# A graph-attention and expert kernel: one of eight mask conversions per batch moved from VectorE to ScalarE

## The edit

The mask with number 3 of each batch from the second on is made by ScalarE: a relu of the integer piece into the mask buffer, a wait until that is written, and a sign of the mask buffer in place. In ScalarE's order it stands behind the last logarithm of a batch and ahead of the next eviction, for the second batch ahead of everything in the batches. Waits on masks count the two makers apart.

```diff
+AQ = 3
+        def masked(eng, n):
+            b, q = n // NP, n % NP
+            if b >= 1 and q == AQ:
+                eng.wait_ge(s_mka, b)
+            else:
+                eng.wait_ge(s_mask, n + 1 - max(0, b - 1) - (b >= 1 and q > AQ))
...
             for n in range(RAWS, AHEAD):
-                sp.wait_ge(s_mask, n - RAWS + 1)
+                masked(sp, n - RAWS)
                 sp.dma_start(raw[:, n % RAWS, :], piece(n)).then_inc(s_adj[n % RAWS], 16)
...
                 if first == 0:
-                    pe.wait_ge(s_mask, NP * b + GB * (h + 1))
+                    if h == 0:
+                        pe.wait_ge(s_mka, b)
+                        pe.wait_ge(s_mask, NP + (NP - 1) * (b - 1) + AQ)
+                    else:
+                        pe.wait_ge(s_mask, NP + (NP - 1) * b)
...
+            def act_mask(b):
+                n = NP * b + AQ
+                act.wait_ge(s_adj[n % RAWS], 16 * (n // RAWS + 1))
+                act.wait_ge(s_at, 2 * b - 1)
+                act.activation(mask[:, AQ, :], raw[:, n % RAWS, :], ACT.Relu).then_inc(s_mks, 1)
+                act.wait_ge(s_mks, b)
+                act.activation(mask[:, AQ, :], mask[:, AQ, :], ACT.Sign).then_inc(s_mka, 1)
+
+            act_mask(1)
+
             def batch(c):
...
                 log_roots(c)
                 log_theta(c)
+                if c + 2 < NB:
+                    act_mask(c + 2)
...
                     place(c - 3)
-                if b < NB - 1:
-                    make_mask(b + 1, 3)
                 if c >= 1:
                     variance(c - 1)
...
-            for q in range(GB):
+            for q in range(AQ):
                 make_mask(1, q)
```

More of the change, by code:

```diff
@@ L255, in gnn_moe_kernel @@
         s_mask = sem("mask_ready")
+        s_mka = sem("act_mask_ready")
+        s_mks = sem("act_mask_first_pass")
         s_at = sem("halves_done")
@@ L371, in _ @@
                 for n in range(AHEAD, PIECES):
-                    sp.wait_ge(s_mask, n - RAWS + 1)
+                    masked(sp, n - RAWS)
                     sp.dma_start(raw[:, n % RAWS, :], piece(n)).then_inc(s_adj[n % RAWS], 16)
-            sp.wait_ge(s_mask, PIECES - 2)
+            masked(sp, PIECES - 3)
+            masked(sp, PIECES - NP + AQ)
             sp.dma_start(w1, w1_in).then_inc(s_w, 16)
-            sp.wait_ge(s_mask, PIECES)
+            masked(sp, PIECES - 1)
             sp.dma_start(w2, w2_in).then_inc(s_w, 16)
```

## The computation

```python
x = x + gnn(layernorm(x), adj)        # x: 4096 x 128, adj: 4096 x 4096 int32
x = x + moe(layernorm(x))             # 8 experts, 2 per row

# in gnn:
e = h @ a_att[:F_] + (h @ a_att[F_:]).T
att = jnp.where(adj > 0, e, MASK_FILL)
att = jax.nn.softmax(att, axis=1)
h_prime = att @ h
emb = jax.nn.elu(h_prime)
emb = proj(emb, c)
out = expmap0(jax.nn.sigmoid(logmap0(emb, c)), c)
```

## Baseline

| | |
|---|---|
| time, median of 3 | 451.72 us (451.69 to 451.93) |
| profiled execution: its time, its span | 451.93 us, 450.2 us |
| VectorE busy | 296.5 us (66%) |
| ScalarE busy | 247.4 us (55%) |
| TensorE matmuls busy | 339.4 us (75%) |
| mask comparisons on VectorE | 64, mean 1,220 ns, 77.2 us |
| attention matmuls of the batches after the first | 448, mean 415 ns, 115.1 us |
| granted TensorE clock, 75 to 110, 110 to 145, 145 to 180 us | 0.95, 0.95, 0.87 |
| moved by DMA in the same stretches | 422, 397, 374 GB/s |

### One profiled run, no edit

How to read it: one execution, slowest core, us unless ns; L and a number is a source line. 1 busy time by engine, 2 the same in 40 slices (tenths; PEclk the granted TensorE clock), 3 DMA queues, 4 the chain that set the end, 5 groups by cost and what they waited for, 6 DMA issues and landing times.

```text
span 450.2 us, 9336 instructions
## 1 busy us (share of the span) xinstructions
PE 339.4 (75%) x2213; PEld 297.7 (66%) x2213; DVE 296.5 (66%) x1225; ACT 247.4 (55%) x877; POOL 172.5 (38%) x243
## 2 busy tenths in 40 slices
PE   0824999999799797989930330799999999999700
PEld 0722777787677685868730220799999999999700
DVE  0698865677768877696757868166666666666344
ACT  1352714548574756629466010488787878888600
POOL 4000000000000736437377566066566667666700
PEclk9975999989989897898955555699999999999955
DMA  4999979999999999858411113122222222222179
GB/s 91 395 419 424 406 290 421 424 419 421 420 413 354 361 371 388 317 195 317 164 53 41 36 43 96 47 61 73 65 78 63 71 66 70 70 70 72 42 268 297
DMA packets 34497, 97.82 MB, mean 217 GB/s; under 512 B 5922, under 2 KB 20512, under 8 KB 26016
## 3 DMA queue, kind: packets, MB, share of 16 engines
q1 hardware_dynamic: 29968, 87.94, 52.4%
q0 software_dynamic: 4496, 9.52, 6.0%
HBM read 85.29 MB, written 12.14 MB: 216 GB/s over the span
## 4 chain that ended last, share of the span: by engine, by line
PE 56%; DVE 17%; ACT 9%; issue 5%; DMA 5%; POOL 3%; SPq 2%; POOLq 0%; DVEq 0%
PE ps L649 15%; PE ps L658 14%; PE ps L542 11%; DVE mask L951 4%; PE ps L554 3%; POOL disp L473 3%; PE ps L565 2%; PE ps L513 2%; PE ps L564 2%; PE ps L640 2%; DMA vraw<-in_w_gcn 2%; DMA yplane<-planes 1%; PE ps L500 1%; PE ps L586 1%; ACT te L788 1%
## 5 line engine op out<-in xcount | busy, mean ns | idle before, releaser
L542 PE MATMUL ps<-mask,g 128*128 128x512 f32 x448 | 115.1, 415 | 10.5 <-DVE mask L951 10.5
L542 PEld LDWEIGHTS ps<-mask,g 128*128 128x128 f32 x448 | 88.0, 200 | 31.4 <-DVE mask L951 12.6
L458 POOL TENSOR_TENSOR still<-nhalf 128x1 f32<-128x1 f32 x80 | 21.3, 266 | 223.4 <-DVE slot L1285 176.0
L873 ACT ACTIVATE hT<-ps,b1c 128x128 f32<-128x128 f32 x288 | 81.8, 375 | 2.7 <-PE ps L649 2.7
L951 DVE TENSOR_SCALAR mask<-raw 128x2048 fp32r<-128x2048 int32 x64 | 77.2, 1220 | 4.7 <-PE ps L554 2.3
L473 POOL DMA_INDIRECT disp<-xrow,slot x64 | 72.3, 1130 | 18.3 <-issue 18.3
L649 PE MATMUL ps<-xsT,w1c 128*128 128x128 f32 x576 | 79.2, 282 | 0.0
L481 POOL DMA_INDIRECT planes<-ys,yid x72 | 72.3, 1004 | 11.8 <-issue 11.4
L658 PE MATMUL ps<-w2c,hT 128*128 128x128 f32 x576 | 75.8, 275 | 0.0
L649 PEld LDWEIGHTS ps<-xsT,w1c 128*128 128x128 f32 x576 | 72.5, 198 | 0.4
L658 PEld LDWEIGHTS ps<-w2c,hT 128*128 128x128 f32 x576 | 70.0, 192 | 0.0
(11 more groups left out here) (221 smaller groups left out, 500.7 us busy)
## 6 DMA issues: line engine op xcount, KB each, us to landing
raw<-in_adjT SPq DMA_DIRECT2D x64, 1024.0 KB, 8.7
xs<-disp SPq DMA_DIRECT2D x72, 65.0 KB
w<-in_w SPq DMA_DIRECT2D x2, 2048.0 KB, 10.1
yplane<-planes SPq DMA_DIRECT2D x16, 256.0 KB, 5.2
x<-in_x_rows SPq DMA_DIRECT2D x4, 512.0 KB, 8.8
xT<-in_xT SPq DMA_DIRECT2D x4, 512.0 KB, 9.2
out<-x SPq DMA_DIRECT2D x8, 256.0 KB, 5.5
planes<-ys,yid POOLq DMA_INDIRECT x72
```

The costliest lines, as they stand in the source:

```text
L542: m = mmul(ps[par][:], g[:, k, HALF * h + a, :], edges[:, a], start=(h == 0 and a == 0 and k == 0), stop=(h == 1 and a == HALF - 1 and k = ...
L873: m = act.activation(hT[:, j % 4, k * P:(k + 1) * P], ps[j % 4][:, k * P:(k + 1) * P], ACT.Gelu, bias=b1c[:, j % 4, k:k + 1])
```

## A guess before measuring

The prediction took the kernel, where the change acts, to be bound by a once-a-batch loop through VectorE and ScalarE. Its sum was 451.7 - 6.1 + 1.3 = 446.9 us; it predicted 446.7 us, range 442.5 to 451.0.

## Measured

Change in run time: -1.4%.

The changed kernel took 445.34 us (median of 6, 445.08 to 448.36); the kernel before took 452.11 us beside it (median of 6). The ratio is 0.9859, with a 95% interval of 0.9838 to 0.9881, so by the ratio 6.4 us of 452 are gone (the two medians are 6.8 us apart). The profiled execution of the changed kernel took 448.36 us (span 446.5 us), 3 us over its median; a second profile, among the experiments, had 446.49 us (span 444.7 us).

What follows compares the result with a forecast made beforehand.

Steps and rivals of the forecast that it cites:

- 5 x 1.22 us: VectorE ahead of the variance step: taking the fourth comparison off the VectorE-ScalarE loop saves 6.1 us over five batches.
- TensorE would start on the third mask: Start of a later batch on TensorE: the passes end near 145.4 us, the third mask is not ready before 145.98.
- The two passes fit: ScalarE after a batch's last logarithm: 1.9 us a pass, 4.1 us both with hand-over, inside 4.93 us of idle time.
- The added 1.3 us for the first batches: First batches, where TensorE doesn't wait for masks: passes end after TensorE would have started, costing about 1.3 us once.
- The clock, for which nothing was counted: TensorE's granted clock, 0.87 in 145 to 180 us: smaller gaps may keep it somewhat higher; counted as nothing.
- The strongest rival: ScalarE's passes take about 8 us, delaying eviction and deviation: six turns 0.7 us longer, about 456 us; slower had chance 0.10.

## Afterwards

### Why the prediction was right

The prediction was 446.7 us (its sum came to 446.9), between 442.5 and 451.0; the kernel took 445.34 us against 452.11 us. The forecast gain of 5 us compares with 6.4 us by the ratio.

- **Main cause: VectorE's 1.22 us in a loop that all later batches pass.** The prediction read in the chain of waits that VectorE's fourth comparison lay on the path in five batches, ahead of the variance step that ScalarE waits for, and took off 5 x 1.22 us. This held, though in two of the five (from 171.5 and 197.9 us) the chain went from the mask on to TensorE and not to the variance step. From one load of the sigmoid's table on ScalarE to the next, the later batches took 24.0 to 24.2 us before and 22.9 to 23.0 us after, in two profiles of each kernel, wherever no stretch of TensorE at its lower clock made them longer. With an operation of 1.22 us put at the old place on VectorE, everything else as changed, the batches were back at 24.17 to 24.24 us, with no piece of TensorE on their chain of waits, and the kernel at 449.69 us.
- **What the prediction left out: a second loop, through TensorE.** It said that TensorE would start on the third mask, and gave that no part in the gain. But VectorE can't write the first mask of the next batch before TensorE is through the first half of this one, and TensorE starts when its last mask is made. With the kernel before altered only so that the fourth comparison came behind the variance step, this loop took 24.9 us in its shortest turn, and the kernel 465.73 us. In the kernel before it was shorter by the 1.40 us that the variance step takes ahead of the mask there, about 23.5 us (an estimate), 0.6 us under the 24.1 us of the other loop. With TensorE's start held until the variance step was done, and VectorE relieved, batches took 23.7 to 23.9 us and the kernel 449.46 us; that hold is 0.54 us longer than the old wait for the mask, which again gives about 23.4 us (an estimate). About 1.1 to 1.4 us of this loop are TensorE at its lower clock: 16 attention products took 4.8 to 5.1 us in these two runs, and 3.69 us at 2.4 GHz. By these estimates, relieving VectorE with TensorE's start left late would have brought a batch some 0.6 us, about half of what it got. The change does both, since ScalarE makes the mask while VectorE makes the third: 1.4% of the time, against 0.6% for either half alone.
- **The two passes fit, as priced.** One pass was estimated at 1.9 us and both at 4.1 us; they took 1.90 and 1.92 us, 3.85 us together, for integer as for float input. ScalarE had waited about 4.9 us for TensorE at that place. The Trainium skill, "ScalarE: Activation LUTs", section "What ACT_TABLE_LOAD costs", gives 186 ns plus 0.833 ns a column for an activation with immediate scale and bias; for 2,048 columns that is 1.89 us, by an estimate from that page, and the trace agrees with 1.90 to 1.92 us.
- **The added 1.3 us for the first batches did not come.** The prediction let the passes end after TensorE would have started there. In the first profile the pairs for the third and fourth batch ended at 81.74 and 101.25 us, and the evictions behind them started at 82.95 and 102.46 us, after ScalarE had stood idle for 1.21 us each time. In the second profile the piece of the fourth batch came late, its pair ended at 102.48 us and TensorE waited 0.89 us for it; the table load behind it came at 103.99 us, no later than the 104.06 us of the first profile. With the sign pass left out altogether the ratio to the kernel before was 0.9867, not better than 0.9859 with it.
- **The clock, for which nothing was counted, worked both ways.** Both profiles of the kernel before have one batch of 26.4 us, 2.3 us over its neighbours, where TensorE stood 2.47 or 1.76 us for the fourth mask and within 2 us of its restart worked at 1.2 GHz. Neither profile of the changed kernel has such a batch. But both have one of 24.2 to 24.3 us, 1.3 us over the undisturbed ones: TensorE, no longer held at the start of a batch, now comes early to the small products that count the rows for the experts, waits there (2.69 and 3.03 us) and falls to the lower clock. The first profile has another of 24.0 us, behind a wait of 2.08 us for VectorE's third mask. The tail behind the last attention products is 1.6 to 1.8 us longer too; 0.9 to 1.1 us of that are the last small products with the evicted sums, as the chain of waits shows (start us, us, what), here first of the kernel before and then of the changed one, the last ten of these products and, behind the dots, a reciprocal on VectorE:

```profile
223.77 0.41 PE ps L565 x2
224.19 0.42 PE ps L564 x2
224.60 0.41 PE ps L565 x2
225.02 0.42 PE ps L564 x2
225.44 0.69 PE ps L565 x2
...
239.48 0.24 DVE bt L921
```

```profile
217.92 0.58 PE ps L581 x2
218.50 0.73 PE ps L580 x2
219.23 0.72 PE ps L581 x2
219.95 0.73 PE ps L580 x2
220.69 0.72 PE ps L581 x2
...
234.70 1.02 DVE bt L949
```

The other 0.7 us are in that reciprocal, which stands on the chain for 1.02 us instead of 0.24. It ended at 235.69 us, and GpSimd's fill of a buffer, 0.98 us long, ran beside it until 235.66 us; the second profile has the same pair (234.51 and 234.48 us). In the kernel before the fill started only behind the tail (240.72 us). That VectorE stood because of the fill is read from these times; no run tested it.

- **The sum.** Between the second profiles of both kernels, the first load of the table comes 1.8 us earlier, the four batches behind it take 6.1 us less, the fifth 0.1 us less, and the tail 1.6 us more: 6.4 us in all, which is also the difference of the spans. Between the first profiles it is 1.0 + 4.75 + 0.1 - 1.8 = 4.0 us (the spans differ by 3.7 us), since two batches of the changed kernel fell to the lower clock there. So the forecast's size came out right partly by luck: it took off 1.3 us for the first batches, which did not come, and counted nothing for the lower clock and the tail, which gave and took a like amount.
- **The strongest rival** had passes of about 8 us that hold up the eviction. They took 3.85 us, and the only waits for a late piece, two in the second profile, came to 1.3 us together.

What stays open is why the clock falls soon after some waits and not after others. That the 2.6 us which stay with VectorE's time put back are the batch of 26.4 us of the kernel before fits the profiles (that run has none), but rests on three of them.

### What to carry to other kernels

When an operation lies between two engines' work in a loop, look for every loop that it lies on: here one through ScalarE and one through TensorE closed within about 0.6 us of each other (an estimate), and relieving one alone brought less than half (0.6% of the time) of what both together brought (1.4%). A wait in front of an engine's next task (ScalarE's 4.9 us ahead of the eviction) is room for work from a busier engine, if the work is ready by the start of that wait and its result is not needed before the other inputs are. A waiting TensorE can cost more than the wait when its clock falls behind it (here batches became 1.1 to 2.3 us longer), so after taking one wait away, look where it waits next.

### What the runs showed of the hardware

- ScalarE took 1.90 us for 128 x 2,048 from int32 to fp32r and 1.92 us from fp32r in place; no table load was added by the relu and the sign (two a batch, as before).
- VectorE's maximum over 1,024 float columns took 1.22 us, as long as its comparison of 2,048 int32 columns into fp32r.
- The granted clock fell to 1.2 GHz within 3 us of TensorE's restart behind waits of 1.76, 1.78, 2.08, 2.47, 2.69, 3.03 and 3.31 us. Behind others of 1.78, 2.42, 2.45 and 3.34 us TensorE worked at 2.4 GHz for the next 4 us and the clock fell only later in the batch (behind the wait of 3.34 us it was 1.00 for 4 us, then 0.82 and 0.50 in two stretches of 2 us). Behind one wait of 2.07 us, with one pass on ScalarE, it stayed at 1.00 for the next 10 us.
- A reciprocal of 128 x 12 on VectorE took 0.23 us by itself and 0.98 to 0.99 us beside GpSimd's fill of 128 x 1,040 floats, with which it ended within 0.03 us, in both profiles of the changed kernel.
